# One 32-step transformer pipeline, with weight parts prepared in the first cross attention and qkv parts loaded in the second

## The diff under test

The raw wqkv, wo and w1 of both layers are passed as one tensor of 128 x 13648. In the tile steps of the first cross attention, 853 columns of it for each of 16 tiles are loaded, split by ScalarE and GpSimd (which works one tile behind) and stored in two DRAM tensors. The parts of wqkv for layer 0, the rotary tables and the q and k scales are loaded during the tile steps of the second cross attention. The setup block goes: its statistics, normalisation and constants are spread over the first steps of the transformer. The two layers are one block with 32 tiles in one pipeline; the parts of layer 1 are loaded over those of layer 0 once their last reader is done, and engines wait for them at steps 17, 19 and 21.

```diff
+        if layer == 0:
+            raw = c.sb("raw", [P, B, CHUNK])
+            high = c.sb("high", [P, B, CHUNK], F32R)
+            low = c.sb("low", [P, B, CHUNK], F32R)
+            s_raw = [c.sem(f"raw{b}") for b in range(B)]
+            s_high = c.sem("high")
+            s_low = c.sem("low")
+            s_split = [c.sem(f"split{b}") for b in range(B)]
...
+        if layer == 0:
+            @block.sync
+            def _(sp):
+                for n in range(NT + 1):
+                    if n < NT:
+                        b = n % B
+                        wait(sp, s_low, n - 1)
+                        sp.dma_start(raw[:, b], A["tf_split"][:, n * CHUNK:(n + 1) * CHUNK]).then_inc(s_raw[b], 16)
+                    if n > 0:
+                        b, cols = (n - 1) % B, slice((n - 1) * CHUNK, n * CHUNK)
+                        sp.wait_ge(s_high, n)
+                        sp.dma_start(split.hi[:, cols], high[:, b].bitcast(F32)).then_inc(s_split[b], 16)
+                        sp.wait_ge(s_low, n)
+                        sp.dma_start(split.lo[:, cols], low[:, b].bitcast(F32)).then_inc(s_split[b], 16)
+                for b in range(B):
+                    sp.wait_ge(s_split[b], 32 * NT // B)
+
+        if early is not None:
+            s_early = c.sem("early")
+
+            @block.sync
+            def _(sp):
+                early.load(sp, A, split, s_early)
...
+                if layer == 0 and have1:
+                    pool.wait_ge(s_high, n1 + 1)
+                    wait(pool, s_split[a], 32 * i1)
+                    pool.nop(nofuse=True)
+                    pool.tensor_tensor(low[:, a], raw[:, a], high[:, a], ALU.subtract).then_inc(s_low, 1)
...
+                if layer == 0 and (not isinstance(i, int) or i < TB):
+                    act.wait_ge(s_raw[b], 16 * (i + 1))
+                    wait(act, s_split[b], 32 * i)
+                    act.activation(high[:, b], raw[:, b], ACT.Identity).then_inc(s_high, 1)
...
+SPLIT_SHAPE = {"wqkv": (KC, 3 * INNER), "wo": (IC, D), "w1": (KC, 2 * HID)}
+SPLIT_COLS = sum(k * n for k, n in SPLIT_SHAPE.values())
+SPLIT_AT = {name: sum(k * n for k, n in list(SPLIT_SHAPE.values())[:i]) for i, name in enumerate(SPLIT)}
+CHUNK = DEPTH * SPLIT_COLS // NT
...
+    def load(self, sp, A, split, sem):
+        load_parts(sp, self, split, "wqkv", 0, sem)
+        for i, name in enumerate(("q_scale", "k_scale")):
+            for layer in range(DEPTH):
+                sp.dma_start(self.qks[:, layer, i, :],
+                             A["L1_ffn_" + name][layer:layer + 1, :].to_broadcast([P, DHEAD])).then_inc(sem, 16)
+        sp.dma_start(self.rots[:], A["rotary"].rearrange("k (w p) d -> p k w d", p=P)).then_inc(sem, 16)
+        sp.wait_ge(sem, 16 * (3 + 2 * DEPTH))
...
-def transformer(nc, keep, A):
-
-    with ExitStack() as ctx:
-        tf = Transformer(Core(nc, ctx, "tf"))
-        transformer_setup(nc, keep, tf, A)
-        for layer in range(DEPTH):
-            transformer_layer(nc, keep, tf, A, layer)
...
-        @block.scalar
-        def _(act):
-            split_hi(act, tf, 0, 0)
-
-        @block.vector
-        def _(dve):
-            row_statistics(dve, keep, range(NT), s_st, s_mv)
-            split_lo(dve, tf, 0, 0)
-            dve.wait_ge(s_rs, 2)
-            for n in range(NT):
-                dve.tensor_scalar(tf.y[:, n, :], keep.x[:, n, :], keep.mv[:, n, 0:1], keep.rstd[:, n:n + 1],
-                                  ALU.subtract, ALU.mult)
...
+def load_parts(sp, tf, split, name, layer, sem):
+
+    k, n = SPLIT_SHAPE[name]
+    c0 = layer * SPLIT_COLS + SPLIT_AT[name]
+    for to, src in ((tf.hi, split.hi), (tf.lo, split.lo)):
+        sp.dma_start(to[name][:].rearrange("p k n -> p (k n)").bitcast(F32), src[:, c0:c0 + k * n]).then_inc(sem, 16)
...
+def stages(eng, step, hooks):
+
+
+    def body(i, layer):
+        for s in range(UN):
+            if isinstance(i, int) and UN * i + s in hooks:
+                hooks[UN * i + s]()
+            f = Step(i, s, 5, layer)
+            f.live = f.live and s % 2 == 1
+            step(*(Step(i, s, k, layer) for k in range(5)), f)
+
+    body(0, 0)
     with eng.Fori(1, NT // UN) as i:
-        for s in range(UN):
-            loop_body(i, s)
-    for s in range(UN):
-        body(NT // UN, s)
-
-
-def transformer_layer(nc, keep, tf, A, layer):
-
-
-
-    final = layer == DEPTH - 1
+        body(i, 0)
+    body(NT // UN, None)
+    body(NT // UN + 1, None)
+    with eng.Fori(NT // UN + 2, 2 * NT // UN) as i:
+        body(i, 1)
+    body(2 * NT // UN, None)
+
+
+STEPS_TF = DEPTH * NT
...
+            load_parts(sp, tf, split, "wo", 0, s_wout)
+            load_small(sp, tf, A, s_small)
+            load_parts(sp, tf, split, "w1", 0, s_win)
+            load_w2(sp, tf, A, 0, s_wlast)
+
+            sp.wait_ge(s_qkv, 3 * NT)
+            load_parts(sp, tf, split, "wqkv", 1, s_wqkv)
+            sp.wait_ge(s_t, 2 * NT)
+            sp.dma_start(tf.rots[:], A["rotary"].rearrange("k (w p) d -> p k w d", p=P)).then_inc(s_table, 16)
+            sp.wait_ge(s_wo, NT)
+            load_parts(sp, tf, split, "wo", 1, s_wout)
+            sp.wait_ge(s_w1, FC * TB)
+            load_parts(sp, tf, split, "w1", 1, s_win)
+            sp.wait_ge(s_w2, TB)
+            load_w2(sp, tf, A, 1, s_wlast)
...
+            def early():
+                constants()
+                rstd(1)
+                clear()
+                for w in range(2, TB):
+                    rstd(w)
+
+            hooks[1] = early
+            stages(pool, step, hooks)
...
-            stages(pe, step, {0: lambda: pe.wait_ge(tf.s_lo, len(SPLIT) * layer + 1),
-                               1: lambda: pe.wait_ge(s_zk, 2 * IC + 2),
-                               3: lambda: [
-                pe.wait_ge(tf.s_lo, len(SPLIT) * (layer + 1)), pe.wait_ge(tf.s_whole, 16 * WHOLE * (layer + 1))]})
+            stages(pe, step, {
+                1: lambda: [pe.wait_ge(s_zk, 2 * IC + 2)],
+                3: lambda: [pe.wait_ge(s_wout, 32), pe.wait_ge(s_const, 11), pe.wait_ge(s_win, 32),
+                            pe.wait_ge(s_wlast, 32)],
+                17: lambda: pe.wait_ge(s_wqkv, 32),
+                19: lambda: pe.wait_ge(s_wout, 64),
+                21: lambda: [pe.wait_ge(s_win, 64), pe.wait_ge(s_wlast, 64)]})
...
-            stages(act, step, {
-                1: lambda: [split_hi(act, tf, layer, 1), split_hi(act, tf, layer, 2),
-                            act.wait_ge(s_zk, 2 * IC + 2)],
-                3: lambda: act.wait_ge(tf.s_whole, 16 * WHOLE * (layer + 1))})
-            if layer + 1 < DEPTH:
-                split_hi(act, tf, layer + 1, 0)
+            stages(act, step, {1: lambda: act.wait_ge(s_zk, 2 * IC + 2), 3: lambda: act.wait_ge(s_small, 16 * SMALL)})
...
+            statistics(0)
+            statistics(1)
+            normalised(0)
+            for w in range(2, TB):
+                statistics(w)
+            dve.wait_ge(s_z, 4)
...
-            stages(dve, step, {1: lambda: [split_lo(dve, tf, layer, 1),
-                                           dve.wait_ge(s_zk, 2 * IC + 2)],
-                               2: lambda: split_lo(dve, tf, layer, 2),
-                               3: lambda: dve.wait_ge(tf.s_whole, 16 * WHOLE * (layer + 1))})
-            if layer + 1 < DEPTH:
-                split_lo(dve, tf, layer + 1, 0)
+            stages(dve, step, {
+                1: lambda: [normalised(1), table(0),
+                            dve.wait_ge(s_zk, 2 * IC + 2), dve.wait_ge(s_const, 11)],
+                2: lambda: [normalised(w) for w in range(2, 5)],
+                3: lambda: [normalised(w) for w in range(5, TB)] + [dve.wait_ge(s_small, 16 * SMALL)],
+                17: lambda: table(1)})
...
+    split = [a.pop("L1_ffn_" + name) for name in SPLIT]
+    a["tf_split"] = np.concatenate([np.swapaxes(w[layer].reshape(-1, P, w.shape[-1]), 0, 1).reshape(P, -1)
+                                    for layer in range(DEPTH) for w in split], axis=1)
```

More of the change, by code:

```diff
@@ L160, in row_rstd, with attention @@
                        ALU.pow).then_inc(s_rs, 1)
-def attention(nc, keep, A, layer):
+def attention(nc, keep, A, layer, split, early=None):
     pre = f"L{layer}_xattn_"
@@ L180, in attention @@
         project(nc, keep, A, pre, layer, qT, kmain, krest, vmain, vrest, woT, gbo, kept)
-        attend(nc, keep, pre, layer, qT, kmain, krest, vmain, vrest, woT, gbo, kept)
+        attend(nc, keep, pre, layer, qT, kmain, krest, vmain, vrest, woT, gbo, kept, A, split, early)
 def project(nc, keep, A, pre, layer, qT, kmain, krest, vmain, vrest, woT, gbo, kept):
@@ L586, in steps, with attend @@
         step(n // B, n % B)
-def attend(nc, keep, pre, layer, qT, kmain, krest, vmain, vrest, woT, gbo, kept):
+def attend(nc, keep, pre, layer, qT, kmain, krest, vmain, vrest, woT, gbo, kept, A, split, early):
     LAG = 2
@@ L1627, with __init__, add @@
 UN = 4
+SPLIT = ("wqkv", "wo", "w1")
```

(217 more changed lines are left out.)

62 lines of the change are left out of this document (6 added, 56 removed).

## What the kernel has to compute

```python
x = x + tanh(g_xattn[0]) * cross_attention_0(layernorm(x), ctx)     # 16 heads, 154 context rows
x = x + tanh(g_ffn[0])   * mixture_of_experts(layernorm(x))         # 64 experts, 8 per token
x = x + tanh(g_xattn[1]) * cross_attention_1(layernorm(x), ctx)
x = x + tanh(g_ffn[1])   * transformer(layernorm(x))                # below

def layer(x, wqkv, qs, ksc, wo, lg, lb, w1, b1, w2, b2):            # run twice, l = 0, 1
    h = shift_token(x)             # the second half of the columns comes from the token before
    q, k, v = split(h @ wqkv, 3)   # 8 heads of 64
    q, k = rotary_xpos(l2norm(q) * qs, l2norm(k) * ksc)
    x = x + local_attention(q, k, v) @ wo        # window 128, own and previous window
    h = shift_token(x)
    h = (h - mean) / sqrt(var + 1e-5) * lg + lb
    a, g = split(h @ w1 + b1, 2)                 # 682 each
    return x + (a * gelu(g)) @ w2 + b2
```

## Where the time went without the edit

| what | value |
|---|---|
| time, median of 3 runs | 2126.51 us (2123.39 to 2127.04) |
| the profiled execution's own time | 2121.7 us |
| its span, first to last instruction | 2119.7 us |
| granted TensorE clock, mean | 0.919 |
| PE (matmul) busy | 1682.1 us, 79% |
| VectorE (DVE) busy | 1231.0 us, 58% |
| ScalarE (ACT) busy | 858.6 us, 41% |
| GpSimd (POOL) busy | 873.0 us, 41% |

### Profiler output for the unedited kernel

One profiled execution on the slowest core, in us unless ns is written; L12 is line 12 of the kernel. 1 busy time (PEld: TensorE's weight loads), 2 busy tenths in 40 slices (PEclk: granted clock), 3 DMA queues, 4 the chain that ended last, 5 costly groups with the idle time before them and its releaser, 6 DMA issues. The chain is left out here.

```text
span 2119.7 us, 36470 instructions
## 1 busy us (share of the span) xinstructions
PE 1682.1 (79%) x10804; PEld 1275.3 (60%) x10805; DVE 1231.0 (58%) x3345; ACT 858.6 (41%) x2019; POOL 873.0 (41%) x899
## 2 busy tenths in 40 slices
PE   4899669799999999044399838888888578888875
PEld 2677436567777776021277626777776467777764
DVE  5577579333333333796777567666665476676652
ACT  1455322233333333011155526545554255555541
POOL 4111214577776776040111036544443264454530
PEclk8999889899999999577699968999999889999998
DMA  2000200566565474810000030000000300000001
GB/s 71 1 0 0 92 20 1 165 207 220 185 212 173 159 234 133 322 31 0 3 0 0 0 104 1 1 1 0 1 0 1 102 1 1 1 0 0 0 1 40
DMA packets 78446, 131.74 MB, mean 62 GB/s; under 512 B 18540, under 2 KB 61600, under 8 KB 76320
## 3 DMA queue, kind: packets, MB, share of 16 engines
q1 hardware_dynamic: 59552, 75.74, 11.3%
q0 software_dynamic: 18816, 55.07, 7.9%
HBM read 101.84 MB, written 28.84 MB: 62 GB/s over the span
## 5 line engine op out<-in xcount | busy, mean ns | idle before, releaser
L1526 PE MATMUL ex_psG<-ex_wgu,ex_xT 128*128 x672 | 244.0, 486 | 0.4 <-ACT ex_xT L1546 0.3
L2159 ACT ACTIVATE tf_pm<-tf_pm,tl_nb,tl_rqk 128x256 f32<-128x256 f32 x256 | 150.6, 591 | 184.6 <-DVE tl_nb L2355 184.6
L1569 DVE TENSOR_TENSOR ex_hd<-ex_sg,ex_psG 128x176 f32<-128x176 f32 x168 | 56.7, 338 | 281.3 <-ACT ex_sg L1556 281.3
L1499 POOL DMA_INDIRECT moe_outs<-ex_yo,ex_idxs x168 | 166.1, 989 | 89.6 <-issue 53.0
L1493 POOL DMA_INDIRECT ex_xg<-moe_rows,ex_idxb x168 | 163.4, 972 | 51.9 <-issue 44.2
L1532 PE MATMUL ex_psD<-ex_wd,ex_hT 128*128 x672 | 172.6, 379 | 0.6 <-ACT ex_hT L1551 0.6
L1532 PEld LDWEIGHTS ex_psD<-ex_wd,ex_hT 128*128 128x128 f32 x672 | 127.6, 190 | 44.8 <-issue 0.8
L1526 PEld LDWEIGHTS ex_psG<-ex_wgu,ex_xT 128*128 128x128 f32 x672 | 114.3, 190 | 64.4 <-issue 14.9
L773 ACT ACTIVATE ad_pT<-ad_psT 128x512 f32<-128x512 f32 x160 | 92.1, 596 | 124.7 <-PE ad_psT L696 124.7
L1977 POOL TENSOR_TENSOR tl_rl<-tl_mv,tf_eps 128x1 f32<-128x1 f32 x32 | 6.1, 191 | 326.2 <-DVE tl_mv L2370 326.2
L648 POOL TENSOR_TENSOR ad_xb<-keep_x_sb,at_gbo 128x256 f32<-128x256 f32 x32 | 23.5, 733 | 257.5 <-DVE keep_x_sb L813 257.5
(11 more groups left out here) (362 smaller groups left out, 4714.6 us busy)
## 6 DMA issues: line engine op xcount, KB each, us to landing
ex_wgu<-L_ffn_guT SPq DMA_DIRECT2D x64, 352.0 KB
co_a<-moe_outs SPq DMA_DIRECT2D x16, 1024.0 KB
ex_wd<-L_ffn_dT SPq DMA_DIRECT2D x64, 176.0 KB
tf_pm<-L_ffn_wqkv SPq DMA_DIRECT2D x2, 1536.0 KB
ex_xg<-moe_rows,ex_idxb POOLq DMA_INDIRECT x168, 3.4
moe_outs<-ex_yo,ex_idxs POOLq DMA_INDIRECT x168, 2.4
keep_x_sb<-x SPq DMA_DIRECT2D x2, 1024.0 KB
moe_rows<-ro_xn SPq DMA_DIRECT2D x4, 512.0 KB, 4.4
```

Of the source, the lines that this page charges most:

```text
L1499: pool.indirect_dma_start(out=dp.outs, out_offset=bass.IndirectOffsetOnAxis(ap=idxs[:, u.s:u.s + 1], axis=0), in_=yo[:, u.s, :], in_offset ...
L1526: mm = pe.matmul(psG[:, a.par, 0:2 * EI], xT[:, a.par, k, :], wgu[:, bass.ds(expert_a % RING, 1), k, :], start=(k == 0), stop=(k == KC - 1))
L2159: ins = act.activation(pm[:, t.s % 2, s, :], pm[:, t.s % 2, s, :], ACT.Exp, bias=nb[:, s:s + 1], scale=rqk[:, t.s % 2, HEADS + s:HEADS + s ...
```

## Measured

Faster: a run takes 2.3% less time than it did.

The changed kernel took 2078.48 us (median of 4 runs, 2076.21 to 2080.05) against 2126.78 us before (4 runs, 2123.39 to 2131.34). The ratio is 0.9771, 95% interval 0.975 to 0.9791. The profiled execution has a span of 2076.2 us against 2119.7 us, so the two traces show 43.5 us of the 48.3 us between the medians; the execution profiled before took 2121.7 us, less than any of the four timed ones.

What follows compares the result with a forecast made beforehand. In the transformer no engine is full and stage-to-stage waits set the pace (48.3 us per tile pair); in the first cross attention PE does. Terms -12 - 33 + 1 = -44 us gave 2083 us, range 2070 to 2098.

Steps and rivals of the forecast that it cites:

- Layer change: Between the transformer's two layers: one pipeline shortens 138 us to 97, saving up to 42 us, about 33 after deductions.
- table products: At the layer change, on VectorE: 3 us set against the saving of up to 42 us.
- a wait for wo: At step 19: about 3 us awaiting wo's parts, since only a short tail of step 18 covers their load.
- a slower pace: In the transformer's full steps: 3 us set against the layer change's saving.
- Entry: Transformer's start: weight load, wqkv's split and normalising of 16 tiles leave the path to the first product, saving about 12 us.
- First cross attention: Added ScalarE and GpSimd work, some 3 us per tile together, fits their idle time; counted as 1 us more.
- The strongest way to a slower kernel: First cross attention: added work delays exp or query parts, 3 us or more per step, 48 in all; slower overall: chance 0.02.
- The two large terms: The transformer's entry, forecast to save 12 us, and its layer change, forecast to save 33 us.

## Looking back

### Why the prediction was right

The forecast was 2083 us (2070 to 2098), a gain of 44 us; measured were 2078.5 us and a gain of 48.3 us.

**Main cause.** The gain comes for the larger part from joining the two 16-tile pipelines into one of 32: with that alone undone the kernel took 2106.8 us, 28.3 us more than the changed kernel's 2078.5. One drain and one fill are gone. Each pair of tiles ends a layer with one output product (the product with w2); the stretch from layer 0's seventh output product to layer 1's first fell from 139.8 to 99.3 us, and with the pipelines apart again it was 131.0 us. The other 20 us or so come with the setup block and the making of weight parts, which left the transformer's entry and the fill of its second layer.

**Layer change, forecast 33 us net.** The step was: 138 us before, two pairs of 48.3 us after, less 9 us for table products, a wait for wo and a slower pace. The gross gain was right: 40.5 us, against up to 42. Net, the trace gives 30.8 us from the first output product to the last. Of the 9 us, the table products and the wait for wo were set at 6: leaving both out made the kernel 5.8 us faster by the medians, and the two pairs around the change took 8.6 us less in the traces. The last 3 us, for a slower pace, were too few and had the wrong reason. Undisturbed pairs were not slower (47.9 us after, 48.3 before), but layer 1 took 6.1 us more than before between its first and last output product, at a mean granted clock of 0.95 against 0.97. Of this, 3.8 us are also there with the pipelines apart (clock 0.96). With the joined pipeline one pair of layer 1 takes 54.4 us, in which VectorE stands 3.15 us at the start of a loop's body. The same wait (3.16 to 3.18 us) and a pair of 53.5 to 53.9 us stand in the traces of both other kernels with the joined pipeline: the one with the early loads moved back, and the one without table products and wo's reload. Before, and with the pipelines apart, no wait there was over 0.7 us and no pair of layer 1 over 50.8 us.

**Entry, forecast 12 us.** The first output product came 14.1 us earlier in the block. The first qkv product was forecast 13 to 14 us into the block and came at 10.7, held by GpSimd's constants and clears; that is 15.2 us earlier than before, of which 1.2 us were lost again while the pipeline filled. Of the early loads, the one of wqkv's parts isn't what makes the entry short: with all of them moved back to the start of the block the first qkv product kept its place, since the load ended when the clears did, and only the rotary tables came late (VectorE stood 6.8 us), for 3 to 4.5 us in the time.

**First cross attention, forecast +1 us.** The added 0.91 us on ScalarE and 2.06 us on GpSimd per tile changed the time of a tile from 10.62 to 10.64 us. GpSimd makes its query parts some 7.5 us ahead of the scores that read them, so the 2 us hold nobody up. The strongest way to a slower kernel, 3 us for each of 16 tiles, did not happen; its time of about 2132 us was also a little high, as the forecast's own terms with 48 us in place of 1 give about 2130 us. The 15 steps from the first tile to the last took 153.2 us before and 154.7 after, close to the forecast, but not for its reason: 1.2 us are one step in which the granted clock fell (0.86 in 229 to 241 us, against 1.00). In the run with the early loads moved back, which keeps the added work, the clock stayed at 1.00 there and the 15 steps took 153.3 us. So the work itself costs a few tenths of a us. The clock fell there in the traces of all three other kernels that keep it, and why is open. At the transformer's start those four traces stand 0.9 to 3.0 us behind the trace of before, so part of this lag is what two executions differ by.

The terms of the sum, -14.1, -30.8, +2.1 and -0.8 us for the end, give the -43.5 us between the profiled executions. The medians differ by 48.3 us, and the runs of the kernel before spread over 9 us, so the sizes of single terms are good to a few us. The two large terms were off by 2 us each in opposite directions, so that their sum came out within 1 us of the 44 is in part chance.

### What to carry to other kernels

Two passes of the same deep pipeline with a barrier between them cost a drain and a fill, and these can be read from the trace: take the time from a late event of one pass to the same early event of the next, and subtract what those steps take at the steady pace. Work moved into another stage cost almost nothing here, where the engine had idle time and the new work stood behind what the bottleneck needs next; ask how far ahead of its reader each buffer is made. When one wait of an entry is removed, look for the one that ends at nearly the same moment: here the weight load and GpSimd's clears ended together, and moving one alone leaves the other in its place.

### What the runs showed of the hardware

**A wait of VectorE at the start of a loop's body.** In the loop of layer 0 pairs of the same work take 47.9, 53.9, 47.9, 51.6 and 47.9 us after the change (48.3, 53.7, 48.3, 51.4 and 48.3 before). In both slow pairs, of either kernel, VectorE stands 3.2 to 3.4 us for "issue" at the same operation, the first of the loop's body. Timeline of VectorE after:

```profile
1384.18 0.18 DVE L2336 RECIPROCAL tl_ri<-tl_rs 128x4 f32<-128x4 f32 x1
1387.73 0.69 DVE L2317 TENSOR_TENSOR tl_ta<-tl_psA,ea_rots 128x512 f32<-128x512 f32 x1 [3.37 <-issue]
```

One pair earlier the same two operations follow each other at once (1336.37 and 1336.57). Between 1380 and 1392 us the instruction queue moved three packets. In the steps written out at the layer change, no VectorE wait for issue over 0.1 us shows between 1555 and 1785 us, and with the table products and the wait for wo left out four pairs in a row took 47.2 to 47.9 us there. The Trainium skill, "Runtime: NRT & Kernel Launch", section "Instruction fetch mechanics", says that a taken branch whose target isn't in the current window of instructions forces a fetch by DMA before execution goes on; the place of these waits, at a turn of the loop, agrees, though not every turn has one, and no run here tests it. In layer 1 of the kernel before the wait at the same place was only 0.6 to 0.7 us, and so it was with the pipelines apart; in the joined pipeline one turn of layer 1's loop has 3.15 us there. What decides between the two is open.

**Such a wait costs clock as well.** Windows of the changed kernel around that wait (stretch, length, PE, PEld, DVE, ACT, POOL, clock):

```profile
1384.00:1387.00 3.00, 2.96 (x22) 2.45 (x20) 0.30 (x2) 1.11 (x4) 0.74 (x2) 1.00 0.02 5
1387.00:1390.00 3.00, 0.23 (x2) 0.20 (x2) 2.27 (x6) 0.88 (x2) 0.84 (x1) 1.00 0.01 3
1390.00:1393.00 3.00, 1.18 (x14) 0.77 (x14) 2.88 (x7) 2.50 (x8) 2.61 (x3) 0.81 0.00 0
1393.00:1396.00 3.00, 3.00 (x27) 2.67 (x24) 1.98 (x4) 1.49 (x4) 1.87 (x2) 0.50 0.00 0
1396.00:1399.00 3.00, 3.00 (x17) 3.00 (x16) 2.50 (x7) 2.26 (x7) 2.83 (x2) 0.55 0.00 0
```

PE was busy 0.23 of 3 us, and then the granted clock fell to 0.50, the lower of its two levels (1.2 of 2.4 GHz), for some 6 us of full work. It fell once more at 1411 to 1417 us in the same pair. The pair took 53.9 us, 6 more than its neighbours, though the wait itself was 3.4 us. The other slow pair of layer 0 (51.6 us) shows the same order: PE was busy 0.83 us in 1488 to 1491, and the granted clock was 0.50 in 1491 to 1497. The Trainium skill, "TensorE: Matmul & The Clock Gate", section "The HAM clock gate", has the array at 1.2 GHz after idle time and at 2.4 GHz after sustained work; the trace agrees with both levels and with their order.
